# A new plan of PSUM banks and of piece positions for a four-sublayer transformer stream

**Profiler page.** One profiled execution on the slowest core, in us unless ns is written; L12 is line 12 of the kernel. 1 busy time (PEld: TensorE's weight loads), 2 busy tenths in 40 slices (PEclk: granted clock), 3 DMA queues, 4 the chain that ended last, 5 costly groups with the idle time before them and its releaser, 6 DMA issues.

```text
span 1832.1 us, 32295 instructions
## 1 busy us (share of the span) xinstructions
PE 1710.2 (93%) x10962; PEld 639.1 (35%) x10962; DVE 1546.7 (84%) x3347; ACT 1413.8 (77%) x2922; POOL 586.7 (32%) x840
## 2 busy tenths in 40 slices
PE   5999899999999999999999999999999999999995
PEld 2233233424333343333334333343433334333333
DVE  4888899888898888898898889989889898787881
ACT  2778788787878878787887978878787887777872
POOL 4224133151333324223252323315133242433311
PEclk9999999999999999999999999999999999999996
DMA  5232415133051322405133150513305132022310
GB/s 119 65 83 77 106 37 135 49 83 94 26 135 48 100 72 73 116 23 138 48 78 94 61 128 21 135 49 83 95 26 135 48 109 57 31 78 77 83 38 24
DMA packets 161976, 140.96 MB, mean 77 GB/s; under 512 B 38730, under 2 KB 143380, under 8 KB 161812
## 3 DMA queue, kind: packets, MB, share of 16 engines
q1 hardware_dynamic: 160036, 137.92, 28.6%
q10 hardware_dynamic: 1776, 0.98, 0.2%
HBM read 76.99 MB, written 55.57 MB: 72 GB/s over the span
## 4 chain that ended last, share of the span: by engine, by line
PE 64%; DVE 19%; ACT 6%; DMA 4%; issue 4%; POOL 2%; SPq 2%; DVEq 0%; POOLq 0%; ACTq 0%
PE ps L1250 20%; PE ps L1235 14%; DVE neg_max L973 14%; PE ps L1225 9%; PE ps L1271 7%; PE ps L1184 4%; PE ps L1264 3%; ACT probs L742 3%; PE ps L1315 3%; DMA k_stack<-k_rows 2%; PE ps L1276 2%; PE ps L1321 2%; ACT xn L748 2%; DVE bn L949 1%; DVE x L1010 1%
## 5 line engine op out<-in xcount | busy, mean ns | idle before, releaser
L973 DVE TENSOR_REDUCE neg_max<-ps 128x1 f32<-128x512 f32 x2048 | 1298.0, 680 | 125.3 <-PE ps L1225 119.8
L742 ACT ACTIVATE probs<-ps 128x512 f32<-128x512 f32 x2048 | 1092.8, 601 | 263.6 <-PE ps L1235 261.4
L1225 PE MATMUL ps<-k_stack,q_stack 48*128 48x512 bf16 x2048 | 682.5, 391 | 52.3 <-DVE neg_max L973 34.1
L1235 PE MATMUL ps<-q_stack,k_stack 50*128 50x512 bf16 x2048 | 642.0, 387 | 17.0 <-DVE x L1010 5.6
L1250 PE MATMUL ps<-probs,v_aug 128*32 128x512 f32 x4096 | 555.7, 615 | 0.7 <-ACT o_raw L718 0.7
L1235 PEld LDWEIGHTS ps<-q_stack,k_stack 50*128 50x128 bf16 x2048 | 148.3, 94 | 533.4 <-ACT probs L742 253.1
L1225 PEld LDWEIGHTS ps<-k_stack,q_stack 48*128 48x128 bf16 x2048 | 155.9, 94 | 244.9 <-DVE neg_max L973 204.7
L594 POOL TENSOR_TENSOR rstd<-vpe,half_neg 128x4 f32<-128x4 f32 x64 | 64.6, 1009 | 320.7 <-DVE vpe L964 320.6
L647 POOL TENSOR_TENSOR ht<-up,gs 128x512 f32<-128x512 f32 x48 | 61.1, 1272 | 228.4 <-ACT up L718 228.4
L1250 PEld LDWEIGHTS ps<-probs,v_aug 128*32 128x32 f32 x4096 | 80.8, 108 | 137.3 <-issue 77.7
L748 ACT ACTIVATE xn<-x,shift,rstd 128x128 f32<-128x128 f32 x192 | 80.5, 486 | 34.2 <-POOL shift L596 34.2
(11 more groups left out here) (117 smaller groups left out, 1587.8 us busy)
## 6 DMA issues: line engine op xcount, KB each, us to landing
q_stack<-q_rows SPq DMA_DIRECT2D x128, 192.0 KB, 3.8
k_stack<-k_rows SPq DMA_DIRECT2D x128, 192.0 KB, 4.7
rden_all<-rden_rows SPq DMA_DIRECT2D x64, 256.0 KB
q_rows<-qp SPq DMA_DIRECT2D x32, 384.0 KB, 2.6
k_rows<-kp SPq DMA_DIRECT2D x32, 384.0 KB, 2.8
q_rows<-qp SPq DMA_DIRECT2D x32, 256.0 KB, 3.1
k_rows<-kp SPq DMA_DIRECT2D x32, 256.0 KB, 2.9
x_in<-in_L_attn_x SPq DMA_DIRECT2D x16, 256.0 KB, 2.9
```

The costliest lines, as they stand in the source:

```text
L742: act.activation(probs[:, g % RING, :], home("score", (l, b, u)), ACT.Exp).then_inc(exps, 1)
L973: dve.tensor_reduce(neg_max[l][:, pair // 2, col:col + 1], home("max", (l, b, n)), AX.X, ALU.max, negate=True).then_inc(max_taken, 1)
L1225: pe.matmul(home("max", (l, b, m)), q_stack[l][row:row + KROWS, pair, tok:tok + 128], k_stack[l][row:row + KROWS, pair, :], start=True, st ...
L1235: pe.matmul(home("score", (l, b, u)), k_stack[l][row:row + AROWS, pair, tok:tok + 128], q_stack[l][row:row + AROWS, pair, :], start=True, ...
```

**Old kernel.**

- time, median of 3: 1833.82 us (1829.62 to 1837.93)
- profiled execution: its own time / its span: 1833.82 us / 1832.1 us
- granted TensorE clock, mean: 0.98
- TensorE matmul busy: 1710.2 us (93%)
- VectorE busy: 1546.7 us (84%)
- ScalarE busy: 1413.8 us (77%)
- pool engine busy: 586.7 us (32%)
- chain that ended last, by engine: PE 64%, DVE 19%, ACT 6%, DMA 4%, issue 4%

**Task.**

```python
def reference(...):  # x is 16 x 512 x 128, float32
    x = x + _L0_attn_ref(_layernorm(x), ...)   # 16 heads of 8, softmax(q k / sqrt(8)) v, projection
    x = x + _L0_ffn_ref(_layernorm(x), ...)    # silu(x Wg) * (x Wu), then Wd; 384 hidden
    x = x + _L1_attn_ref(_layernorm(x), ...)   # 16 heads of 8, q and k RMS-normed per head
    x = x + _L1_ffn_ref(_layernorm(x), ...)    # base matrix + 8 softmax-gated rank-8 experts
    return x
```

**Change tried.** Two things are changed, and no instruction is added or taken away. The ring of scores keeps banks 0, 1, 2 and nine pieces; the ring of maxima keeps banks 3, 4, 5 and takes `v0` and `pr0`; all other pieces share bank 7 alone, so each of them waits until the piece before it has been read. And the positions in the tables of all engines are moved, most by one to six units.

```diff
--- before.py
+++ after.py
@@ -43,46 +43,46 @@
 
 PARTS_OF = {"q0": 2, "k0": 2, "v0": 2, "v1": 2, "rt": 2, "pr0": 4, "pr1": 4, "dn": 4, "out": 4, "qka": 2, "qkb": 2,
             "g0": 2, "u0": 2, "g1": 2, "u1": 2, "g2": 2, "u2": 2}
-PE_AT = {"A": {"m0": -8, "m1": 8, "m2": 26, "m3": 41},
-         "P0": {"xt0": -3, "q0": 9, "q0+": 9, "k0": 15, "k0+": 15},
-         "P0_fast": {"xt0": 2, "q0": 6, "q0+": 6, "k0": 12, "k0+": 12},
+PE_AT = {"A": {"m0": -7, "m1": 8, "m2": 25, "m3": 41},
+         "P0": {"xt0": -3, "q0": 6, "q0+": 6, "k0": 17, "k0+": 17},
+         "P0_fast": {"xt0": 2, "q0": 4, "q0+": 4, "k0": 7, "k0+": 7},
          "V0": {"v0": 15, "v0+": 15},
          "M1": {"pr0": 19, "pr0+": 19, "xt1": 27, "g0": 30, "g0+": 30, "u0": 33, "u0+": 33, "g1": 33,
-                "g1+": 33, "u1": 35, "u1+": 35, "g2": 37, "g2+": 37, "u2": 39, "u2+": 39, "dn": 46, "dn+": 46,
-                "xt2": 54, "qka": 56, "qka+": 56, "qkb": 59, "qkb+": 59},
-         "M2": {"qt": 15, "kt": 15, "v1": 19, "v1+": 19},
-         "E": {"pr1": 22, "pr1+": 22, "xt3": 41, "rt": 45, "rt+": 45, "ct": 65, "out": 69, "out+": 69}}
+                "g1+": 33, "u1": 36, "u1+": 36, "g2": 36, "g2+": 36, "u2": 39, "u2+": 39, "dn": 45, "dn+": 46,
+                "xt2": 53, "qka": 55, "qka+": 55, "qkb": 55, "qkb+": 55},
+         "M2": {"qt": 15, "kt": 17, "v1": 19, "v1+": 19},
+         "E": {"pr1": 22, "pr1+": 22, "xt3": 40, "rt": 45, "rt+": 45, "ct": 65, "out": 69, "out+": 69}}
 ACT_AT = {"A": {"save0": 36, "save1": 67},
-          "P0": {"part0_q0": 11, "part0_k0": 26},
-          "P0_fast": {"part0_q0": 8, "part0_k0": 15},
-          "S0": {"xn0a": 44, "xn0b": 49},
-          "M1": {"tqa": 56, "tqb": 59, "xn1": 24, "xn2": 51, "sq0": 57, "sq1": 59},
-          "M2": {"tv1a": 19, "tv1b": 19, "part0_q1": 15, "part0_k1": 19},
-          "E": {"xn3a": 31, "xn3b": 38, "gexp": 55}}
-DVE_AT = {"A": {"inv0": 45, "inv1": 73},
-          "S0": {"st0a": 22, "st0b": 27, "mo0": 30, "fa0": 34},
+          "P0": {"part0_q0": 7, "part0_k0": 24},
+          "P0_fast": {"part0_q0": 4, "part0_k0": 8},
+          "S0": {"xn0a": 43, "xn0b": 53},
+          "M1": {"tqa": 55, "tqb": 55, "xn1": 25, "xn2": 50, "sq0": 55, "sq1": 56},
+          "M2": {"tv1a": 19, "tv1b": 19, "part0_q1": 17, "part0_k1": 19},
+          "E": {"xn3a": 32, "xn3b": 37, "gexp": 50}}
+DVE_AT = {"A": {"inv0": 43, "inv1": 73},
+          "S0": {"st0a": 26, "st0b": 29, "mo0": 30, "fa0": 35},
           "V0": {"tv0a": 15, "tv0b": 15},
-          "M1": {"add0": 19, "st1": 20, "mo1": 20, "gm0": 31, "gm1": 33, "gm2": 37, "down": 46, "st2": 46,
-                "mo2": 46, "nw0": 59, "nw1": 61, "nw2": 65, "nw3": 66, "nw4": 66},
+          "M1": {"add0": 19, "st1": 19, "mo1": 20, "gm0": 31, "gm1": 34, "gm2": 37, "down": 46, "st2": 46,
+                "mo2": 46, "nw0": 58, "nw1": 60, "nw2": 63, "nw3": 64, "nw4": 65},
           "E": {"add1": 23, "st3a": 24, "st3b": 26, "mo3": 27, "fa3": 28, "ro0": 45, "ro1": 47, "ro2": 48,
-                "ga0": 54, "ga1": 56, "ga2": 59, "fin": 69}}
-POOL_AT = {"A": {"no0": 64, "no1": 78},
-           "S0": {"nf0": 44},
-           "P0": {"r1_q0": 32, "r1_k0": 40, "r2_q0": 46, "r2_k0": 43},
-           "P0_fast": {"r1_q0": 8, "r2_q0": 14, "r1_k0": 14, "r2_k0": 18},
-           "M1": {"nr0": 66, "nr1": 66, "nr2": 66, "nf1": 22, "um0": 29, "um1": 33, "um2": 40, "nf2": 54},
-           "M2": {"sc0": 4, "sc1": 5, "r1_q1": 13, "r2_q1": 17, "r1_k1": 17, "r2_k1": 23},
-           "E": {"nf3": 26, "mix": 52}}
-SP_AT = {"A": {"rows0": -5, "rows1": 9, "rows2": 32, "rows3": 42, "den0": 41, "rden0": 57, "den1": 72,
+                "ga0": 52, "ga1": 58, "ga2": 61, "fin": 69}}
+POOL_AT = {"A": {"no0": 58, "no1": 76},
+           "S0": {"nf0": 37},
+           "P0": {"r1_q0": 26, "r1_k0": 30, "r2_q0": 43, "r2_k0": 38},
+           "P0_fast": {"r1_q0": 4, "r2_q0": 9, "r1_k0": 9, "r2_k0": 11},
+           "M1": {"nr0": 64, "nr1": 64, "nr2": 65, "nf1": 25, "um0": 29, "um1": 33, "um2": 44, "nf2": 51},
+           "M2": {"sc0": 3, "sc1": 5, "r1_q1": 12, "r2_q1": 17, "r1_k1": 17, "r2_k1": 17},
+           "E": {"nf3": 31, "mix": 51}}
+SP_AT = {"A": {"rows0": -5, "rows1": 9, "rows2": 27, "rows3": 42, "den0": 41, "rden0": 59, "den1": 70,
                 "rden1": 73},
-         "P0": {"out_p0": 59, "half0_p0": 62, "half1_p0": 92},
-         "P0_fast": {"out_p0": 18, "half0_p0": 37, "half1_p0": 66},
-         "S0": {"lx": 9},
-         "M1": {"lr0": 72},
-         "M2": {"out_p1": 21},
-         "H1": {"cpx2": -19, "half0_p1": 39, "half1_p1": 39},
-         "H1_tail": {"cpx2": 43, "half0_p1": 34, "half1_p1": 62},
-         "E": {"store": 79}}
+         "P0": {"out_p0": 51, "half0_p0": 68, "half1_p0": 97},
+         "P0_fast": {"out_p0": 23, "half0_p0": 31, "half1_p0": 63},
+         "S0": {"lx": 7},
+         "M1": {"lr0": 57},
+         "M2": {"out_p1": 16},
+         "H1": {"cpx2": -14, "half0_p1": 34, "half1_p1": 38},
+         "H1_tail": {"cpx2": 33, "half0_p1": 29, "half1_p1": 61},
+         "E": {"store": 76}}
 
 
 M1_EARLY = -16
@@ -143,20 +143,21 @@
     return (*ATTENDS[n], t % UNITS) if 0 <= n < LAST else None
 
 
-A_PIECES = ('u0', 'u1', 'u2', 'qt', 'm0', 'm1', 'm2', 'm3', 'xt0', 'k0', 'xt1', 'xt2', 'ct', 'g0', 'g1', 'g2', 'pr1', 'out', 'dn', 'v0', 'q0', 'pr0', 'qka', 'qkb')
-V_PIECES = ('v1', 'xt3', 'rt', 'kt')
-A_RING, V_RING = (0, 1, 2, 7), (3, 4, 5)
-FIRST_BANK = 7
+A_PIECES = ('u0', 'u1', 'u2', 'qt', 'kt', 'xt3', 'qka', 'qkb', 'v1')
+V_PIECES = ('v0', 'pr0')
+A_RING, V_RING, PIECE_RING = (0, 1, 2), (3, 4, 5), (7,)
 
 
 def ring_of(kind):
 
-    return A_RING if kind == "score" or kind in A_PIECES else V_RING
+    if kind == "score" or kind in A_PIECES:
+        return A_RING
+    return V_RING if kind == "max" or kind in V_PIECES else PIECE_RING
 
 
 def ring_entries():
 
-    entries = {A_RING: [], V_RING: []}
+    entries = {A_RING: [], V_RING: [], PIECE_RING: [("begin", 0)]}
     for t in TIMES:
         for kind, a in (("score", attend_at(t)), ("max", max_at(t)), *((name, at(PE_DUE, name, t)) for name in PIECES)):
             if a is not None:
@@ -171,16 +172,14 @@
 def bank_of(kind, a):
 
     ring = ring_of(kind)
-    return ring[PLACE[kind, a] % len(ring)] if (kind, a) in PLACE else FIRST_BANK
+    return ring[PLACE[kind, a] % len(ring)] if (kind, a) in PLACE else PIECE_RING[0]
 
 
 def held_before(kind, a):
 
     ring = ring_of(kind)
     n = PLACE[kind, a] - len(ring)
-    if n >= 0:
-        return ENTRIES[ring][n]
-    return ("begin", 0) if bank_of(kind, a) == FIRST_BANK else (None, None)
+    return ENTRIES[ring][n] if n >= 0 else (None, None)
 
 
 def wide(ap, dim, n):
```

**Forecast.** The prediction took TensorE's in-order stream as the bound. Its terms, +22 for the later layer-1 cast, -12 and -3 for moved pieces, +5 for three score banks, summed to +12 us: 1846 us, range 1812 to 1885.

**After the run.** The kernel now needs 0.6% more time.

The kernel after takes 1843.68 us (median of 9 runs, 1833.91 to 1851.75) against 1833.12 us for the kernel before (9 runs, 1824.73 to 1837.93): ratio 1.006, 95% interval 1.0033 to 1.0087, so 10.6 us slower.

A forecast was written before the change was run, and what follows sets the result against it.

The forecast's parts named there:

- the ring plan: Score and max rings: 12 us gained on scores, 3 us on maxima, 5 us lost with three score banks.
- TensorE's in-order stream sets the pace: Steady stretch: TensorE busy 104.5 of about 109 us per batch; the idle 4.5 us is the most any plan returns.
- The later cast of q in layer 1: Layer-1 row chain: cast two units later, 1.7 us per batch, up to 22 us lost over 13 steady batches.
- 5 were forecast: Score ring: three banks in place of four let ScalarE's exps lag one unit less, 5 us lost.
- 15 were forecast: Pieces moved out of both rings: 12 us gained on the score ring and 3 us on the max ring.
- the 12 forecast: Score ring: VectorE's pieces leave, ending score waits for residual adds and value copy; 22 us at most, 12 counted.
- The other side: Loaned banks matter more than their number: half of each batch's 4.5 us idle returns, 1800 us; chance of faster 0.29.

**Why the prediction was right in direction and size, and wrong in its terms.**

A slot is one of the 32 attentions, 64 units long; two slots make one batch. The q and k of layer 1 reach TensorE as a stack loaded from DRAM in every even slot.

**The outcome.** The forecast was 12 us slower for a measured 10.6 us. That it came so near was luck: one term was far too large, two inside the ring plan were far too small, and most of the moved positions had no term at all.

**What bounds the kernel.** That TensorE's in-order stream sets the pace held: TensorE is busy 104 us of 109 in both kernels, and an undisturbed batch takes 107.96 us before and 107.49 us after.

**The later cast of q in layer 1 (ScalarE's part0_q1, two units down the table), forecast at 1.7 us a batch and up to 22 us in all, was the mis-sized term.** Two units in the table did not become two units of time. With the cast alone put back, the pool engine's first subtraction began 11.1 us into the slot instead of 11.9, so the two units were worth 0.8 us; other moved positions had brought the work before it forward, so against the kernel before (11.5) it came only 0.4 us later. The mean wait for the stack (from the start of the matmul before to the start of the first that needs it, slots 4 to 26) rose from 0.94 to 1.40 us, 5.6 us for the 12 slots. And it was not the main cause: with the cast put back the wait was 0.68 us, less than before the change, and the kernel still took 1.0059 of before's time (1.0031 to 1.0087); with a subtraction cut out of both kernels the changed one waited 0.44 us against 0.98 us and was still 0.5% slower.

**The ring plan, forecast as a gain of 10 us (12 and 3 gained, 5 lost), has no sign of its own.** With the new rings alone, at the old positions, the kernel took 1846.84 us against 1829.21, 0.9% more: a loss. With the new positions alone it took 1858.27 us against 1829.21, 1.4% more, and the new rings bring that down to 0.6%: a gain of 0.8 points, some 14 us. So the forecast's sign holds at the new positions only, and the terms inside it were too small. With the score ring cut to three banks and nothing else changed the kernel took 1903.69 us against 1832.59, 3.9% more: 71 us where 5 were forecast, though measured with the pieces still in that ring. The pieces' new places returned about 54 us of that where 15 were forecast. In TensorE's own idle time the two sides are smaller: the waits of scores for the residual adds and the value copy, 9.2 us before, went down to 0.2 us, near the 12 forecast, while those for exps rose from 5.0 to 25.5 us. The page had shown the wait for exps as the commonest wait of all, 253 us; it was read as overlapped and therefore cheap. With three banks more of it was no longer overlapped. The last slot shows it in a stretch with hardly any other work for TensorE, timeline of TensorE, before and then after:

```profile
1790.11 1.06 PE L1250 MATMUL ps<-probs,v_aug 128*32 128x512 f32 x8
1791.11 1.03 PE L1235 MATMUL ps<-q_stack,k_stack 50*128 50x512 bf16 x4
1792.07 1.06 PE L1250 MATMUL ps<-probs,v_aug 128*32 128x512 f32 x8
```

```profile
1802.97 0.60 PE L1234 MATMUL ps<-q_stack,k_stack 50*128 50x512 bf16 x3
1804.05 0.39 PE L1234 MATMUL ps<-q_stack,k_stack 50*128 50x512 bf16 x1 [0.47 <-ACT probs L741]
1804.36 1.07 PE L1249 MATMUL ps<-probs,v_aug 128*32 128x512 f32 x8
1805.36 0.60 PE L1234 MATMUL ps<-q_stack,k_stack 50*128 50x512 bf16 x3
```

Value matmuls come in groups of four units. With four banks the four scores run on between two groups, 1.96 us from one group to the next (1790.11 to 1792.07). With three, three scores go out, the fourth waits for an exp (0.47 us idle), and the group takes 2.39 us (1802.97 to 1805.36). Over three groups in a row that is 1.56, 2.30 and 1.96 us before and 2.39 us each time after. All five kernels with three score banks have the three times 2.39 us, and none of the three with four banks, at old positions or new. ScalarE pays too, timeline of after:

```profile
1803.40 2.06 ACT L741 ACTIVATE probs<-ps 128x512 f32<-128x512 f32 x4 [0.33 <-PE ps L1234]
1805.79 2.07 ACT L741 ACTIVATE probs<-ps 128x512 f32<-128x512 f32 x4 [0.33 <-PE ps L1234]
```

It idles 0.33 us before every four exps of this stretch. The last slot took 43.05 us before and 45.58 us after, and 42.9 and 45.4 us in the pair with the subtraction cut out, where the clock was full in the slot.

**The main cause of the outcome** is that each half of the change costs time by itself, 0.9% for the rings and 1.4% for the positions, and together they make up for only a part of it, 0.6%. In the rings it is the fourth score bank, worth 3.9%, of which the pieces' new places give back 3.0 points. Which of the moved positions cost the 1.4% was not tested. With them alone an undisturbed batch was as long as before (108.04 us against 107.96), so their cost lies in disturbed slots, where the wait for the stack was 1.60 us on average, and at the start and the end. The intervals of 0.9% and 0.6% overlap, so whether the new positions gain anything on top of the new rings is not settled. The Trainium skill, page "PSUM — Partial Sum Buffer", section "Summary: rules for kernel authors", says to evacuate promptly because the space is tight. On the tightness the runs agree, with the 71 us for one bank of the score ring.

**Where the 10.6 us stand in time** is read from one profiled execution of each kernel, so it is less sure. In slots 4 to 27 the shorter period gives 12 times 0.47 us, 5.6 us, and the stack wait takes 5.6 us back. Beyond that, the granted clock was at its lower level for 41 us of slots 4 to 27 after and 27 us before, and an odd slot with 3.4 us of it took 1.2 us longer than one without. At 0.35 us for each such us, an estimate from that pair of slots, the two kernels are equal there, 1298 us each (1307.3 less 9.5, 1312.8 less 14.4). The last four slots and the end cost 5.5 us more, and 4.6 us more in the pair with the subtraction cut out; 2.5 us of either stand in the last slot. The clock may account for much of the rest: its mean over ten runs was 0.974 after, and 0.979 and 0.977 over 14 and 23 runs before. Within one kernel's runs 0.001 of mean clock went with 0.6 to 0.8 us (kernels with ten runs or more), so the difference is worth an estimated 2 to 4 us. Why the lower level lasts longer in after was not settled.

**The other side** (pieces out of the way give half of the idle time back, 1800 us) had a true part, the 54 us, but against a bank whose loss, 71 us at the old positions, it had taken as small.

**What to carry to other kernels.**

A buffer that hides a wait makes the wait look free: before taking a PSUM bank from a ring, count how many results the producer must emit between two blocking instructions (here four scores between two groups of value matmuls), and measure what the bank is worth with one run that takes it away. When the stream orders of several engines and the ring of banks were set for each other, one half of such a change says little about the whole: here 0.9% and 1.4% slower by halves, 0.6% together. And a position in an in-order stream is no time: two units of the table, priced at 1.7 us, moved the work behind it by 0.8 us, and the other moved positions halved that.

**What the hardware showed unexpectedly.**

**Standstills and the granted clock.** Between the setup and the last slot the granted clock fell from 2.4 to 1.2 GHz 13 times before the change and 9 times after. All but one of these falls began within 2.5 us after TensorE had stood for 0.89 us or more, waiting for a stack or for VectorE's row maxima. A wait for the maxima of 0.97 us stands in every odd slot from 3 to 27, and a fall followed it in seven of these 13 slots before and in two after, so its length alone does not decide it. One of them in before, and the window behind it (the last three numbers are the granted clock, the DMA share and GB/s):

```profile
1114.06 0.39 PE L1225 MATMUL ps<-k_stack,q_stack 48*128 48x512 bf16 x1 [0.97 <-DVE neg_max L973]
```

```profile
1115.20:1118.40 3.20, 3.20 (x15) 0.50 (x8) 2.26 (x6) 2.59 (x7) 1.21 (x2) 0.50 0.00 0
```

Most stretches at the lower level lasted 3.4 us. After the change two lasted 13.7 us, following waits for the stack of 2.01 and 1.88 us, while a wait of 2.19 us before the change was followed by 3.4 us. The windows around slot 10 of before:

```profile
614.00:624.50 10.50, 9.45 (x62) 2.02 (x59) 10.46 (x26) 8.49 (x18) 4.94 (x6) 1.00 0.67 179
626.80:640.00 13.20, 13.02 (x84) 3.72 (x85) 10.69 (x21) 8.84 (x19) 1.45 (x2) 0.87 0.23 56
```

The Trainium skill, page "TensorE: Matmul & The Clock Gate", section "A second HAM failure mode: psum-queue depth-cycling", says that small idle times from cycling through banks can make the clock oscillate. The traces do not bear it out here. The kernel with three score banks and all pieces in their ring had the most such waits (741) and one of the highest mean clocks, 0.985; six of its eight falls up to the last slot came behind a stack or a row maximum, two behind short waits that ended with one for an exp (0.47 and 0.85 us). In the changed kernel TensorE stood 0.85 to 0.86 us for an exp in each odd slot from 3 to 25, and no fall came right behind any of these.

**Code loading beside data.** In after, the wait for the layer-1 stack varied from 0.3 to 2.5 us in slots whose work is the same. The DMA view of after, in slot 14 and then in slot 16 (queue lines; issues: count, KB, us to landing):

```profile
q8 instruction: 1, 0.02, 0.5%
...
k_rows<-kp SPq DMA_DIRECT2D x1, 128.0 KB, 4.4
```

```profile
q1 hardware_dynamic: 1905, 2.15, 82.3%
...
k_rows<-kp SPq DMA_DIRECT2D x1, 128.0 KB, 2.6
```

In slot 16 there is no line of an instruction queue, and the same 128 KB landed in 2.6 us instead of 4.4. Over slots 4 to 26 of after, the seven slots in which instruction packets moved between the rows' departure and the stack's arrival waited 1.88 us on average, the five others 0.73 us; before, 1.20 us (seven) and 0.56 us (five). The other six traces have the same order: 1.08 against 0.52 us with the rings alone, 2.07 against 0.94 with the tables alone, 0.95 against 0.31 with the cast put back, 0.80 against 0.27 with three score banks, and, with a subtraction cut out, 1.07 against 0.79 before and 0.45 against 0.41 after. The packets come in the same seven slots each time (in the last two traces in slot 4 too), so the slots themselves may differ; no run took the packets away. The Trainium skill, page "Runtime: NRT & Kernel Launch", section "Instruction fetch mechanics", says that instructions come in 16 KiB blocks over DMA and that the cost is mostly hidden. The trace agrees on the size (0.02 MB in one packet, and other packets of 0.01 MB); for a transfer that TensorE was waiting for, the traces suggest, and do not show, that it is not always hidden.
